# Writing a 4 MB expanded bias table in eight transfers, each behind a context set's fetches

### Which function is being tuned?

```python
x = x + _L0_xattn_ref(_layernorm(x), ctx_1024, w_sim, b_sim, W_qv, b_qv)
#   Sim = c @ w1 + q @ w2 + (c * w3) @ q.T + b;  A = softmax(Sim);  hq_hat = A @ q;  ...
x = x + _L0_attn_ref(_layernorm(x), Wq, Wkv, Wo, bo, rel_emb)
#   dots = q @ k.T * scale + _rel_bias(rel_emb, n);  attn = softmax(dots);  (attn @ v) @ Wo + bo
x = x + _L0_ffn_ref(_layernorm(x), ...)
```

### What does the change do?

The transfer of `bias_table` is split along its 128 repeats into eight transfers of 16 repeats (512 KB each). The first is issued where the single one was, after the fetches of step 2 of SyncE's loop, the others after the fetches of steps 3 to 9. The wait at the end of the stage is for all eight.

```diff
+COPIES = 8
...
                     for h in (2 * st + 4, 2 * st + 5):
                         if h < 2 * B * CS:
                             fetch_N(h)
-                    if st == 2:
-                        sp.wait_ge(s["table_ok"], 1)
-                        sp.dma_start(dram["bias_table"].rearrange("q h (r c) -> (q h) r c", c=SPAN),
-                                     table[:, :].unsqueeze(1).broadcast_to([H, P, SPAN])).then_inc(g.table_out, 16)
+                    if 2 <= st < 2 + COPIES:
+                        if st == 2:
+                            sp.wait_ge(s["table_ok"], 1)
+                        part = slice((st - 2) * P // COPIES, (st - 1) * P // COPIES)
+                        sp.dma_start(dram["bias_table"].rearrange("q h (r c) -> (q h) r c", c=SPAN)[:, part, :],
+                                     table[:, :].unsqueeze(1).broadcast_to([H, P // COPIES, SPAN])).then_inc(g.table_out, 16)
...
-                sp.wait_ge(g.table_out, 16)
+                sp.wait_ge(g.table_out, 16 * COPIES)
```

### What did one profiled run look like?

One profiled execution on the slowest core, in us unless ns is written; L12 is line 12 of the kernel. 1 busy time (PEld: TensorE's weight loads), 2 busy tenths in 40 slices (PEclk: granted clock), 3 DMA queues, 4 the chain that ended last, 5 costly groups with the idle time before them and its releaser, 6 DMA issues. The chain is left out here.

```text
span 686.1 us, 12022 instructions
## 1 busy us (share of the span) xinstructions
PE 604.0 (88%) x4122; PEld 532.6 (78%) x4122; DVE 408.5 (60%) x1054; ACT 396.4 (58%) x788; POOL 358.4 (52%) x305
## 2 busy tenths in 40 slices
PE   7999649999999999988999999866975997999950
PEld 6889538998999999866888888766943887999950
DVE  4555225564556357337999999984685987234433
ACT  5776144766577464228999999974143324466610
POOL 5978245886696564104545454330752854066545
PEclk9999959999999999999999999999998998999985
DMA  8959993345333400011001112013450026057445
GB/s 269 396 168 102 104 330 124 123 154 169 132 129 124 154 1 16 16 61 40 14 29 38 38 38 84 0 62 115 173 184 1 24 77 202 21 162 231 141 113 146
DMA packets 38158, 77.33 MB, mean 113 GB/s; under 512 B 4352, under 2 KB 16192, under 8 KB 37600
## 3 DMA queue, kind: packets, MB, share of 16 engines
q1 hardware_dynamic: 36576, 72.53, 34.9%
q0 software_dynamic: 1536, 4.20, 2.3%
HBM read 60.79 MB, written 15.93 MB: 112 GB/s over the span
## 5 line engine op out<-in xcount | busy, mean ns | idle before, releaser
L620 POOL TENSOR_TENSOR front_cTl<-front_rawT,front_cTh 128x1024 fp32r<-128x1024 f32 x31 | 73.7, 2384 | 49.0 <-ACT front_cTh L464 49.0
L628 POOL TENSOR_TENSOR front_cNl<-front_rawN,front_cNh 128x1024 fp32r<-128x1024 f32 x32 | 76.5, 2392 | 32.1 <-ACT front_cNh L473 32.1
L1088 POOL TENSOR_SCALAR all_lent<-all_lent,heads_recip 128x256 f32<-128x256 f32 x90 | 45.6, 520 | 80.9 <-DVE heads_recip L1127 80.9
L79 PE MATMUL front_pO<-front_cNh,front_pth 128*128 128x256 f32 x256 | 78.1, 305 | 0.0
L489 ACT ACTIVATE front_pth<-front_ring 128x512 fp32r<-128x512 f32 x64 | 38.1, 595 | 62.1 <-PE front_ring L281 61.8
L81 PE MATMUL front_pO<-front_cNh,front_ptl 128*128 128x256 f32 x256 | 72.8, 284 | 0.0
L80 PE MATMUL front_pO<-front_cNl,front_pth 128*128 128x256 f32 x256 | 72.7, 284 | 0.0
L725 DVE TENSOR_TENSOR front_ptl<-front_ring,front_pth 128x512 fp32r<-128x512 f32 x64 | 43.9, 686 | 37.9 <-ACT front_pth L489 37.8
L1041 ACT ACTIVATE all_lent<-all_lent,heads_negmax 128x256 f32<-128x256 f32 x128 | 63.2, 498 | 0.1
L281 PE MATMUL front_ring<-all_ident,front_prob 128*128 128x128 f32 x256 | 39.3, 276 | 17.0 <-DVE front_eh L790 16.4
L79 PE MATMUL front_pS<-front_cTh,front_qh 128*128 128x512 f32 x126 | 50.4, 400 | 0.4 <-DVE front_cTl L825 0.4
(11 more groups left out here) (281 smaller groups left out, 1930.8 us busy)
## 6 DMA issues: line engine op xcount, KB each, us to landing
front_rawT<-ctxT SPq DMA_DIRECT2D x32, 512.0 KB, 5.4
front_rawN<-ctxN SPq DMA_DIRECT2D x32, 512.0 KB, 4.0
bias_table<-front_table SPq DMA_DIRECT2D x1, 4096.0 KB, 43.1
all_room<-fc SPq DMA_DIRECT2D x8, 512.0 KB, 3.7
all_small<-fc SPq DMA_DIRECT2D x8, 512.0 KB, 4.9
heads_bias<-bias_table SPq DMA_DIRECT2D x8, 384.0 KB, 3.3
places<-out_zeros SPq DMA_DIRECT2D x8, 320.0 KB, 8.2
all_x<-Wqk SPq DMA_DIRECT2D x8, 256.0 KB, 3.1
```

Of the source, the lines that this page charges most:

```text
L79: pe.matmul(out, lhs[0], rhs[0], start=start, stop=False)
L620: pool.tensor_tensor(lo, rawT[:, h % RING, :, :], hi.bitcast(F32), ALU.subtract).then_inc(s["cTl_ok"] if st else first_l[half], 1)
L628: pool.tensor_tensor(lo, rawN[:, h % RING, :, :], hi.bitcast(F32), ALU.subtract).then_inc(s["cNl_ok"], 1)
L1088: ins = pool.tensor_scalar(prob[u % 2][:, a, :], prob[u % 2][:, a, :], recip[:, u % 2, a:a + 1], 1.0, ALU.mult, ALU.mult)
```

### How fast was the old version?

| | before |
|---|---|
| time, median of 3 runs | 688.14 us (687.85 to 690.76) |
| the profiled execution: its own time | 687.77 us |
| the profiled execution: its span | 686.1 us |
| TensorE busy | 604.0 us (88%) |
| VectorE busy | 408.5 us (60%) |
| ScalarE busy | 396.4 us (58%) |
| GpSimd busy | 358.4 us (52%) |
| mean granted TensorE clock | 0.954 of full |
| hardware DMA queue q1 | 72.53 MB, 34.9% of 16 engines |

### What was expected?

The prediction took TensorE as the bound of the first stage, where the change acts. It summed 688.1 - 16.4 (gap) - 2.5 (half clock) = 669.2 us, allowed up to a microsecond for contention, and forecast 669.5 us, range 665 to 675.

### What happened to the run time?

New time over old: 0.9727, so faster.

The changed kernel takes 669.91 us in the median of four runs (668.85 to 670.31), against 688.28 us (687.85 to 690.76) for the kernel before. The ratio is 0.9727, 95% interval 0.9703 to 0.975: faster by 2.7%, or 18.4 us.

A forecast was written before the change was run, and what follows sets the result against it.

The forecast's parts named there:

- The first stage is bound by TensorE, and the gap lies on the path: First stage: TensorE is busy throughout except for one gap; later stages start earlier by the wait removed.
- The gap is 16.4 us: First stage: TensorE idles 0.46 us in 70:80, 10 us in 80:90 and 5.90 us in 90:100, together 16.4 us.
- The half clock costs 2.5 us more: First stage, after the gap: TensorE returns at half the granted clock, losing about 2.05 + 0.5 = 2.5 us of work.
- A piece takes about 5.4 us, an eighth: Bias table write: each of eight pieces should take an eighth of the whole transfer's 43.1 us, about 5.4 us.
- The fetches absorb about 27 us: First-stage context fetches: they absorbed roughly 43 - 16 = 27 us before TensorE starved, so 5.4 us per set should disappear.
- DMA about 0.84 busy with the pieces, up to a microsecond lost to contention: First stage: DMA 0.48 busy without the table plus about 0.36 per piece; the busier queue gives back up to a microsecond.
- The slower way, starving in each of eight sets, 713 us: First stage: TensorE starves some 3 us per set plus 2.5 us half clock, 44 us for 19 saved; slower: chance 0.04.
- The 0.3 us that it added for a busier queue: Whole kernel: contention allowance of up to a microsecond; the sum was 669.2 us and the forecast 669.5 us.

### Why was the prediction right?

The main cause of the 18.4 us: before, one 4 MB transfer of 43.1 us stood ahead of a fetch of the context (ctxT) in SyncE's queue. The fetch landed 42.7 us after its issue instead of about 4.3, TensorE stood still for 16.4 us and then lost about 2.4 us at half the granted clock. With the same eight pieces issued all at once behind step 2's fetches the gap stayed (15.86 us; 686.73 us against 687.93 for the kernel before, one run each). Against 689.54 us for the kernel before, timed beside them, the kernel with the transfer whole but on ScalarE's queue took 669.83 us, and with it whole but behind the stage's last fetch 671.08 us; in both the gap was gone. So it is the bytes issued on SyncE ahead of a fetch that cost, not the write itself and not the size of a piece.

- *The first stage is bound by TensorE, and the gap lies on the path.* Right. The second stage's first bias fetch moved from 299.9 to 281.7 us, and the rest kept its length (386.2 and 386.7 us).
- *The gap is 16.4 us.* Right; the timeline has 16.37, and nothing of it is left.
- *The half clock costs 2.5 us more.* Right: the first stage became 18.8 us shorter, 2.4 us more than the gap, and 2.3 us of that are seen in the matmuls just after it (5.56 us before for what takes 3.26 after). With 3 MB ahead of the fetch the gap was 5.20 us and the half clock after it still took some 1.4 us. The Trainium skill, TensorE: Matmul & The Clock Gate, Part 1, says that throttled is the default state and activity releases it; the rows agree in that the clock is 0.50 when work resumes and 1.00 five microseconds on.
- *A piece takes about 5.4 us, an eighth.* Too small: 6.8 us in the median. Transfers of this table of 1, 2, 3 and 4 MB landed after 12.0, 22.3, 32.6 and 43.1 us, so 10.4 us for each MB and some 1.6 us that do not divide; for 512 KB that makes 6.8. It was harmless.
- *The fetches absorb about 27 us.* Mis-sized as a fetch's delay: this took the gap from the transfer's whole duration, 43 - 16. The fetch's own delay was 42.7 - 4.3 = 38.4 us, and less the gap that makes 22 us. With 3 MB ahead of the fetch it landed after 31.5 us, a delay of 27.2 us, and the gap was 5.20 us, which is the delay less 22; had a fetch been able to be 27 us late, there would have been next to none. With 2 MB ahead it landed after 21.9 us, and there was no gap and a time of 670.8 us. Both 22 and 27 us leave ample room for a piece of 6.8 us, so the forecast did not depend on it.
- *DMA about 0.84 busy with the pieces, up to a microsecond lost to contention.* The share was 0.64 to 0.77 in most stretches, 0.82 at most, below the forecast. TensorE's rows show no loss: 10.00 busy in each stretch. With the whole write where no fetch is behind it, the first stage was no shorter than with the pieces: 257.4 us in both from the table's computation to the second stage's first bias fetch, against 276.2 before.
- *The slower way, starving in each of eight sets, 713 us.* It did not occur: ctxT landed in 7.3 us or less between 50 and 180 us.

The forecast was 669.5 us and the measured time 669.91. Its sum took 18.9 us off; the trace shows 18.8 off the first stage, so the mechanism and its price were right. The 0.3 us that it added for a busier queue were not seen in the first stage; the profiled execution took 0.5 us more after it instead, and that the two are so close is chance.

### What carries over to other kernels?

Read a prefetch ring as a time budget: the landing delay of one late fetch less the gap that it caused is the slack (here 38.4 - 16.4 = 22 us), and whatever stands ahead of a fetch in its queue must stay below it. A long transfer that nobody needs soon can be spaced out between the fetches, put on another queue or put behind the last one; all three made the first stage equally long here. Another queue is the least certain of the three: the fetches beside the transfer still took up to 26.0 us, which is about the usual 4.3 and all of the 22 us of slack. Cutting it up without spacing gives next to nothing. Add to a gap the work lost at half clock after it.

### What did the runs show of the hardware that was not expected?

Eight transfers issued in a row held SyncE itself. One issue took 432 ns when spaced and 4,764 ns in the median back to back, 30.2 us for all eight (line 240, from 46.64 us), so the fetch could not even be issued until 76.91 us. The single 4 MB transfer held SyncE as well: the first two ctxT issues behind it took 11.97 and 7.10 us, against 0.55 in the median.

The table's transfer keeps the DMA engines 0.92 busy at only some 105 GB/s, while the fetches after it move 403 GB/s at 1.03. With the table on a queue of its own, the rate was 103 GB/s while the fetches' queue moved nothing (52 to 66 us) and 203 to 226 GB/s at 1.02 once it did (70 to 90 us), and the table took 45.6 us, only 2.5 us more than before. Why it is so slow by itself was not tried; it reads 16 partitions in 2 KB rows.

The second stage began at the full granted clock in the profiled executions of the kernels before, after, with two halves and with eight pieces at once, and at a lower one in the three others. There are 2.4 us without matmuls ahead of it in all. Stretches of 2.00 and 3.00 us from the stage's start, TensorE only; first the kernel after, then the one with the transfer at the tail:

```profile
281.70:283.70 2.00, 1.62 (x7) 1.00 0.41 98
283.70:286.70 3.00, 2.87 (x14) 1.00 0.76 284
```

```profile
281.10:283.10 2.00, 1.60 (x4) 0.65 0.36 89
283.10:286.10 3.00, 3.00 (x10) 0.67 0.80 290
```

From its first to its last bias fetch the stage then took 119.8 us against 118.4. These 1.4 us are in the time of the kernel with the transfer at the tail, whose first stage is as short as any. What decides it is open; it is a reason not to read a microsecond of difference between these kernels as an effect of the transfer.
